# Experts' weights split into halves inside the experts' stage instead of inside self-attention

## The chip, the cores and the metric

The kernel runs on one core of one Trainium2 chip. The time is the device's time in microseconds for one execution of the whole program. A core has five engines that work side by side, each through its own list of instructions in order: TensorE (PE, matrix products; PEld is its loading of weights), VectorE (DVE), ScalarE (ACT), GpSimd (POOL) and SyncE (SP, which only issues DMA transfers). They wait for each other through semaphores. An instruction that waits holds up all that stand behind it on its engine.

## The reference

One block of a Perceiver with 32 sequences of 64 tokens of width 256, so 2048 tokens in all:

```python
x = x + xattn(layernorm(x), ctx, ctx, mask)      # 16 heads, 1601 keys per sequence
x = x + attn(layernorm(x))                       # causal self-attention over 64 tokens, with a gate per token
x = x + ffn(layernorm(x))                        # router over 8 experts, the best 2 per token

# ffn: logits over E = 8 experts from a small attention, top 2, softmax over the two, and for each expert
h1 = x_rep @ w1[e].T                             # w1[e]: (2 * 704, 256)
a, g = jnp.split(h1, 2, axis=-1)
he = silu(a) * g @ w2[e].T                       # w2[e]: (256, 704)
# out[token] = sum over its two experts of score * he
```

All arrays are float32.

## The kernel before

The program has three blocks, each with an own list of work for every engine and a common end: cross-attention, self-attention, and router with experts. All matrix products with large operands run in float16 with each operand kept as two halves: a high one (the number rounded to float16) and a low one (what the rounding left). A product takes three matmuls, high by high, high by low, low by high (`PARTS`).

**Self-attention** has no loops: the order of each engine's steps is written out in lists (`SELF_PE`, `SELF_ACT`, `SELF_DVE`, `SELF_POOL`, `SELF_SP`, L138 to L167), where a name is a kind of step and a number its index. Three banks of PSUM go round among the steps of PE in the order of `SELF_PE`. The stage begins with the last sequence of cross-attention (ZS, ZE, ZL, ZW: scores, exponentials, low halves, values; ZN: its norm), then for chunks of 512 tokens: statistics and normalising (ST, N, XN), transposes (X, XC), projections (Q, K, V, with QH, QL, KH, KL for their halves), stacking by DMA (SQ, SK), a maximum over scores (MX, RM, T, MC, SH), scores and exponentials (S, E), values (W, O), output (A, AC, WO, R: residual added), statistics of the result (SU, NU), its normalising (XU), transposes (TU, CU), the router's projection (RT, RC), and stores of the result and of the normalised rows (AS, XS).

Into these lists the halving of the experts' weights is woven. There are 8 experts and 3 pieces for each, 24 in all: w1 in two pieces, w2 in one. SP loads a piece as float32 (WL, `load_whole`), ACT makes its high half times 64 (HI, L1247), DVE its low half (LW, L1159), and SP stores both halves into a buffer `wsp` in HBM (WS, L1030).

**Router** (L1516 on): DVE works out the two experts of each token and the slot of each in a sorted list of 39 half tiles of 128 rows; each expert's rows are a run of slots. `tei` holds the expert of each half tile. This is a chain on DVE with short products on PE.

**Experts.** The 39 half tiles make 24 tiles (`NT`), 15 of two halves (a pair, 256 rows) and 9 of one (lone, 128 rows). `COUNT` gives how many: lone are tiles 0, 3, 6, 9, 12, 14, 17, 20 and 23. For tile i:
- SP reads the tile's expert from `tei` and loads that expert's halves from `wsp` to `w1p` and `w2p`, of which there are three (`WB`), once tile i - 3 is done with them (`load`, L1445).
- GpSimd gathers the rows of the tile from HBM by an indirect DMA per half tile (`gather`, L1479), two tiles ahead, and adds the result rows to the output in HBM by an indirect DMA with addition per half tile (`scatter`, L1488). A scatter waits until the tile before it has landed (`sc_done`), since rows may repeat.
- PE turns the rows (`turn_rows`), then does the up-projection in three groups u = 0, 1, 2 (`up`, L1755; 24, 24 and 18 matmuls of 256 or 128 columns) and the down-projection (`down`, L1767; 18 matmuls of 256 columns per half tile).
- ACT takes silu of one half of a group (`silu`), DVE multiplies (`gates`, L1647 to L1650, into `he`, two buffers), ACT makes the high half of the product (`high_product`, L1715), DVE the low half (`low_product`, L1630, in `hep`).
- DVE scales the result rows (`keep_y`, L1659).

PE's order for tile i is `up(i, 0)`, `turn_rows(i + 1)`, `up(i, 1)`, `down(i - 1)`, `up(i, 2)`. A group g = 3 i + u of `up` waits for the gates of group g - 2, `gates` of group g for the low product of group g - 2, and `down(i)` for all three low products of tile i. GpSimd's order for step i is `gather(i + 2)`, `scatter(i - 1)`; DVE's is `gates(i, 0)`, `low_product(i - 1, 2)`, `gates(i, 1)`, `low_product(i, 0)`, `low_rows(i + 1)`, `keep_y(i - 1)`, `gates(i, 2)`, `low_product(i, 1)`.

## Time and profile before

| | us |
|---|---|
| median of 3 runs | 1886.67 (1884.86 to 1888.04) |
| the profiled execution, its own time | 1884.02 |
| its span, first to last instruction | 1882.2 |
| PE busy in the span | 1736.2 (92%) |
| DVE busy | 1387.1 (74%) |
| ACT busy | 1307.0 (69%) |
| GpSimd busy | 1293.4 (69%) |

The profile is of one execution. A page divides the span in 40 slices of 47 us and gives the busy tenths of each engine. Groups of instructions are told by line, engine and operation; the time of idleness before an instruction is put down to what ended it. Matmuls are pipelined, so that the time of one is longer than the step from one to the next. "Granted clock" is the share of full speed that TensorE's clock had, 1.0 being 2.4 GHz and 0.5 being 1.2 GHz.

### The profile page before, as it was taken

What the parts mean: (1) busy time and instruction counts of PE and PEld (TensorE: products, weight loads), DVE (VectorE), ACT (ScalarE), POOL (GpSimd) and SP (SyncE); (2) the same over time, 40 slices, a digit from 0 to 9 for tenths busy, and PEclk for the clock granted to TensorE, in tenths of its full rate; (3) what the DMA queues carried; (4) which work ended last, traced back from release to release, by engine and by line L of the source; (5) the groups of instructions that cost most, each with busy time, mean ns of one, the idle gap of its engine ahead of it and who ended that gap; (6) DMA issues with size and microseconds to landing.
All of it is one profiled execution on the core that took longest, in us unless ns stands there. A gap on an engine that the chain in (4) does not pass through costs nothing. (4 is left out here: it accounts for less than half of the span.)

```text
span 1882.2 us, 59167 instructions
## 1 busy us (share of the span) xinstructions
PE 1736.2 (92%) x24673; PEld 1146.0 (61%) x24673; DVE 1387.1 (74%) x3579; ACT 1307.0 (69%) x1610; POOL 1293.4 (69%) x669
## 2 busy tenths in 40 slices
PE   6899999999999999999999999999778993699996
PEld 3566666666666666666666666666534672588885
DVE  7788888888888888888888888788766566544443
ACT  5588788888878888878888878888664442233332
POOL 3488888898888888898898888888652100243442
PEclk9999999999999999999999999999898785799998
DMA  8544445444445544445554545554166674688884
GB/s 274 157 119 121 128 113 156 130 127 112 131 117 151 136 129 112 131 117 146 138 132 111 132 117 142 134 138 104 51 215 203 202 236 148 241 248 254 267 245 119
DMA packets 170923, 290.83 MB, mean 155 GB/s; under 512 B 56162, under 2 KB 138466, under 8 KB 170434
## 3 DMA queue, kind: packets, MB, share of 16 engines
q1 hardware_dynamic: 163170, 276.83, 50.6%
q0 software_dynamic: 7488, 10.23, 2.7%
q8 instruction: 196, 3.21, 0.7%
q14 instruction: 69, 0.57, 0.1%
HBM read 169.80 MB, written 33.16 MB: 108 GB/s over the span
## 5 line engine op out<-in xcount | busy, mean ns | idle before, releaser
L420 POOL TENSOR_TENSOR pl<-pT,ph 128x1024 f16<-128x1024 f32 x416 | 881.7, 2132 | 188.4 <-ACT ph L462 188.2
L679 DVE CUSTOM_DVE_ANT_0 junk<-ring,mbias 128x804 bf16<-128x804 f32 x496 | 491.5, 991 | 155.7 <-issue 150.1
L460 ACT ACTIVATE pT<-score,small 128x1024 f32<-128x1024 f32 (+1 forms) x416 | 464.5, 1117 | 68.0 <-PE score L485 34.0
L462 ACT ACTIVATE ph<-score,small 128x1024 f16<-128x1024 f32 (+1 forms) x416 | 464.5, 1117 | 0.0
L883 PE MATMUL ring<-cp,wkp 128*128 128x402 f16 x1536 | 309.0, 338 | 10.2 <-DVE kst L758 3.3
L894 PE MATMUL ring<-wvp,cp 128*128 128x256 f16 (+1 forms) x2496 | 306.3, 274 | 2.9 <-DVE v L664 1.7
L894 PEld LDWEIGHTS ring<-wvp,cp 128*128 128x128 f16 (+1 forms) x2496 | 233.7, 99 | 78.4 <-issue 21.8
L623 POOL TENSOR_TENSOR cp<-cx,cp 128x804 f16<-128x804 f32 x128 | 252.9, 1996 | 21.5 <-ACT cp L792 21.5
L800 ACT ACTIVATE kh<-ring,small 128x402 f16<-128x402 f32 x256 | 155.2, 606 | 154.9 <-PE ring L883 154.9
L908 PE MATMUL ring<-kh,qm 32*128 32x402 f16 x992 | 253.1, 334 | 4.9 <-DVE mx L679 0.3
L507 PE MATMUL o_acc<-v,pl 128*128 128x33 f16 (+1 forms) x3328 | 240.2, 178 | 0.0
L502 PE MATMUL o_acc<-v,ph 128*128 128x66 f16 x2912 | 219.7, 192 | 1.4 <-POOL pl L420 1.2
L883 PEld LDWEIGHTS ring<-cp,wkp 128*128 128x128 f16 x1536 | 131.9, 98 | 134.7 <-DVE v L664 25.8
L502 PEld LDWEIGHTS o_acc<-v,ph 128*128 128x128 f16 x2912 | 179.6, 97 | 54.8 <-issue 41.7
L507 PEld LDWEIGHTS o_acc<-v,pl 128*128 128x128 f16 (+1 forms) x3328 | 211.8, 96 | 1.6 <-issue 0.8
L485 PEld LDWEIGHTS score<-qst,kst 64*128 64x128 f16 x6656 | 156.3, 97 | 49.2 <-issue 1.1
L670 DVE SCALAR_TENSOR_TENSOR kl<-ring,small,kh 128x402 f16<-128x402 f32 x256 | 160.1, 634 | 21.5 <-ACT kh L800 16.9
L481 PE MATMUL score<-delta,mbias 64*128 64x512 bf16 (+1 forms) x832 | 163.3, 389 | 12.8 <-ACT ph L462 5.7
L655 DVE CAST v<-ring 128x512 f16<-128x512 f32 (+1 forms) x217 | 140.3, 652 | 44.7 <-PE ring L894 41.3
L485 PE MATMUL score<-qst,kst 64*128 64x64 f16 x6656 | 167.0, 191 | 0.0
L1488 POOL DMA_INDIRECT acc_d<-ys,to_row x39 | 63.1, 1617 | 144.9 <-DMA acc_d<-ys,to_row 72.1
L1755 PE MATMUL score<-xp,w1p 128*128 128x256 f16 (+1 forms) x1584 | 151.2, 254 | 5.4 <-DMA w1p<-wsp 5.0
(243 smaller groups left out, 2098.5 us busy)
## 6 DMA issues: line engine op xcount, KB each, us to landing
cx<-in_ctxT SPq DMA_DIRECT2D x32, 1601.0 KB, 6.7
w1p<-wsp SPq DMA_DIRECT2D x24, 1408.0 KB, 8.0
kst<-kh SPq DMA_DIRECT2D x256, 100.5 KB, 2.9
msk<-in_mask SPq DMA_DIRECT2D x64, 400.2 KB, 5.5
kst<-kh SPq DMA_DIRECT2D x256, 99.6 KB, 2.5
wsp<-w_parts SPq DMA_DIRECT2D x24, 704.0 KB, 5.8
w2p<-wsp SPq DMA_DIRECT2D x24, 640.0 KB, 4.3
kst<-kl SPq DMA_DIRECT2D x128, 100.5 KB, 2.7
```

The source lines that it names most:

```text
L420: pool.tensor_tensor(pl[:, u].rearrange("p h q -> p (h q)"), pT[:, u], ph[:, u].rearrange("p h q -> p (h q)"), ALU.subtract).then_inc(pl_r ...
L460: act.activation(pT[0:n, u].rearrange("k (h a q) -> k a h q", a=2, q=S), scored, ACT.Exp, bias=lift[0:n, 0:1], scale=SSCALE)
L462: act.activation(ph[0:n, u].rearrange("k h (a q) -> k a h q", a=2), scored, ACT.Exp, bias=lift[0:n, 0:1], scale=SSCALE).then_inc(exp_done, 1)
L481: pe.matmul(score[0:n, 2 * slot + side, :], mbias[part, j, rows], delta[part, :], start=True, stop=False, skip_group_check=True)
L485: mm = pe.matmul(score[0:n, 2 * slot + side, S * p:S * p + S], kst[j][part, p, rows], qst[part, j, p, :], start=False, stop=True, skip_gro ...
L502: pe.matmul(o_acc[:, at:at + 2 * PW], high, vv.rearrange("k z w -> k (z w)"), start=(kt == 0 and p == 0), stop=last, skip_group_check=True)
L507: mm = pe.matmul(o_acc[:, at:at + PW], low, vv[:, 0, :], start=False, stop=last, skip_group_check=True)
L623: pool.tensor_tensor(cp[:, j, 1, :, chunk(n)], cx[:, :, chunk(n)], cp[:, j, 0, :, chunk(n)], ALU.subtract).then_inc(cl_ready, 1)
L679: dve.tensor_tensor_reduce(junk[:, n % 2], made[:, :, 0:KW], mbias[:, j, 2 * KW * half:2 * KW * half + 2 * KW].rearrange("p (c k) -> p c k ...
L883: mm = pe.matmul(ring[:, bank, 0:KW], wkp[:, z, cc, P * t:P * t + P], cp[:, j, y, cc, chunk(c)], start=(cc == 0 and z == y), stop=(cc == D ...
L894: mm = pe.matmul(ring[0:n, bank, D * half:D * half + D], cp[:, j, z, cc, P * kt:P * kt + n], wvp[:, y, cc, :], start=(cc == 0 and z == y), ...
L908: mm = pe.matmul(to[:, c, 0:KW], qm[rows, j, t], kh[rows, t, chunk(2 * half + c)], start=True, stop=True)
```

## The change

The halving leaves self-attention. The steps WL, WS, HI and LW and the buffer `wsp` go, and the five lists of self-attention are written anew in another order (three of them are shown in part). In the experts' block SP loads the tile's whole float32 weights into `w1s` and `w2s`, three buffers each. For every tile ACT and DVE make the halves: w1 in three slices of 1024, 1024 and 768 numbers per partition (`high_w1`, `low_w1`), w2 in two of 768 (`high_w2`, `low_w2`). `SPLITS` says after which group of which tile each slice is done: two slices after each group of a pair, one after each group of a lone tile, so that the slices are about one tile ahead of their use. The low halves of the products move from DVE to GpSimd, with the order shown; so do the clearing of `he` and of a rest of `w2s`. PE waits for the low halves of the weights (`w1_low`, `w2_low`) where it waited for the loads.

```diff
-PIECES = DC + 1
+STAGES = 3
+W1_PARTS = [slice(4 * P * u, min(4 * P * u + 4 * P, WP)) for u in range(UN)]
+W2_PARTS = [slice(0, UN), slice(UN, FT)]
+PIECES = [("W1", i, n) for i in range(NT) for n in range(UN)]
+for i in range(NT):
+    PIECES[5 * i + 3:5 * i + 3] = [("W2", i, 0), ("W2", i, 1)]
+SPLITS = {}
+for i in range(NT):
+    for u in range(UN):
+        at = UN + sum(len(s) for s in SPLITS.values())
+        SPLITS[i, u] = [q for q in PIECES[at:at + (COUNT[i] if i else 2)] if q[1] < i + WB - (q[0] == "W2" and u < UN - 1)]
...
-SELF_DVE = steps("ZN0 ST0 ST1 ST2 ST3 ST4 N0 ST5 ST6 ST7 ST8 ST9 ST10 ST11 ST12 ST13 ST14 N1 VV0 HS0 VV1 HS1 QL0 QL1 "
-                 "VV2 HS2 VV3 HS3 KL0 KL1 ZN1 VV4 HS4 ST15 VV5 HS5 N2 LW0 LW1 VV6 HS6 QL2 RM0 QL3 VV7 HS7 HN0 KL2 LW2 "
-                 "MC0 KL3 RM1 MC1 LW3 RM2 VV8 HS8 QL4 HR0 RM3 QL5 LW4 HQ0 KL4 VV9 HS9 VV10 HS10 VV11 HS11 LW5 MC2 KL5 "
...
+SELF_DVE = steps("ST0 ST1 ST2 ST3 N0 ZN0 ST4 ST5 ST6 ST7 ST8 ST9 ST10 ST11 N1 VV0 HS0 VV1 ST12 ST13 HS1 ST14 VV2 QL0 "
+                 "HS2 VV3 HS3 QL1 KL0 KL1 VV4 HS4 VV5 HS5 VV6 HS6 KL2 RM0 KL3 VV7 HS7 HN0 VV8 HS8 MC0 VV9 HS9 RM1 QL2 "
+                 "ZN1 QL3 MC1 RM2 ST15 VV10 HS10 MC2 N2 VV11 HR0 HS11 KL4 KL5 RM3 QL4 MC3 HQ0 QL5 RM4 MC4 O0 VV12 HS12 "
+                 "O1 VV13 HS13 R0 SU0 VV14 HS14 VV15 HS15 R1 SU1 RM5 HN1 KL6 RM6 KL7 O2 MC5 MC6 RM7 MC7 QL6 RM8 R2 SU2 "
...
+SELF_SP = steps("RO0 SQ0 SK0 SK1 SH0 RO1 SQ1 SH1 SH2 SK2 SH3 SH4 SQ2 SK3 SH5 SH6 SH7 SH8 SQ3 SH9 AS0 SH10 XS0 AS1 SH11 "
+                "XS1 SH12 SH13 SH14 AS2 XS2 SH15 AS3 XS3")
...
-                    def load_whole(q):
-
-                        e, k, j = q // PIECES, q % PIECES, q % 2
-                        after(sp, w_low, q - 1)
-                        if k < DC:
-                            sp.dma_start(w_whole[:, j], a["w1T"][e, P * k:P * k + P]).then_inc(w_in[j], 16)
-                        else:
-                            sp.dma_start(w_whole[:, j, 0:(FT - 1) * D].rearrange("p (t d) -> p t d", d=D),
-                                         a["w2T"][e, 0:(FT - 1) * P].rearrange("(t p) d -> p t d", p=P)).then_inc(w_in[j], 16)
-                            sp.dma_start(w_whole[:, j, (FT - 1) * D:WP],
-                                         a["w2T"][e, (FT - 1) * P:F].rearrange("r (h f) -> (r h) f", h=2)).then_inc(w_in[j], 16)
...
-                        elif kind == "LW":
-                            j = n % 2
-                            dve.wait_ge(w_high, n + 1)
-                            dve.scalar_tensor_tensor(w_parts[:, j, 1], w_whole[:, j], WSCALE, w_parts[:, j, 0], ALU.mult, ALU.subtract).then_inc(w_low, 1)
...
-                        elif kind == "HI":
-                            e, k, j = n // PIECES, n % PIECES, n % 2
-                            act.wait_ge(w_in[j], 16 * sum(1 if q % PIECES < DC else 2 for q in range(j, n + 1, 2)))
-                            after(act, w_out[j], 16 * (n // 2))
-                            act.activation(w_parts[:, j, 0], w_whole[:, j], ACT.Copy, scale=WSCALE).then_inc(w_high, 1)
...
+            w1s = c2.enter_context(nc.sbuf_tensor("w1s", [P, STAGES, DC, WP], F32))
+            w2s = c2.enter_context(nc.sbuf_tensor("w2s", [P, STAGES, FT, D], F32))
...
                     def load(i, e):
-                        j = i % WB
-                        after(sp, ag_done, UN * (i - WB + 1))
-                        sp.dma_start(w1p[:, j].rearrange("p c z f -> p c (z f)"),
-                                     wsp[e, 0:DC].rearrange("o c p z f -> p (o c) (z f)")).then_inc(w1_in[j], 16)
-                        after(sp, y_done, i - WB + 1)
-                        whole = wsp[e, DC].rearrange("o p z f -> (o p) z f")
-                        sp.dma_start(w2p[:, j, :, 0:FT - 1].rearrange("p z t d -> p z (t d)"), whole[:, :, 0:(FT - 1) * D]).then_inc(w2_in[j], 16)
-                        for z in range(2):
-                            sp.dma_start(w2p[0:FROWS[-1], j, z, FT - 1].rearrange("r (h f) -> r h f", h=2),
-                                         whole[:, z, (FT - 1) * D:WP].rearrange("(r h) f -> r h f", h=2)).then_inc(w2_in[j], 16)
-
-                    for j in range(2):
-                        sp.wait_ge(w_out[j], 16 * (E * PIECES // 2))
+                        j = i % STAGES
+                        after(sp, w1_low, UN * (i - STAGES + 1))
+                        sp.dma_start(w1s[:, j], a["w1T"][e].rearrange("o (c p) f -> p (o c) f", p=P)).then_inc(w1_in[j], 16)
+                        after(sp, w2_low, 2 * (i - STAGES + 1))
+                        whole = a["w2T"][e].rearrange("o f d -> (o f) d")
+                        sp.dma_start(w2s[:, j, 0:FT - 1], whole[0:(FT - 1) * P].rearrange("(t p) d -> p t d", p=P)).then_inc(w2_in[j], 16)
+                        sp.dma_start(w2s[0:FROWS[-1], j, FT - 1], whole[(FT - 1) * P:F]).then_inc(w2_in[j], 16)
+
+                    sp.wait_ge(w2_clear, 1)
                     sp.wait_ge(te_ready, 1)
...
+                    def low_product(i, u):
+
+                        g = UN * i + u
+                        pool.wait_ge(heh_ready, g + 1)
+                        if u == 0:
+                            after(pool, y_done, i - 1)
+                        w = P * COUNT[i]
+                        pool.tensor_tensor(hep[:, i % 2, 1, 2 * u:2 * u + 2, 0:w], he[:, g % 2, 0:2 * w].rearrange("p (t q) -> p t q", t=2),
+                                          hep[:, i % 2, 0, 2 * u:2 * u + 2, 0:w], ALU.subtract).then_inc(hel_ready, 1)
+
+                    pool.wait_ge(xn_stored, 16 * NCH)
+                    pool.wait_ge(acc_stored, 16 * NCH + 16)
+                    pool.memset(w2s[:, :, FT - 1], 0.0).then_inc(w2_clear, 1)
+                    pool.memset(he[:], 0.0).then_inc(he_clear, 1)
                     pool.wait_ge(rows_ready, 1)
-                    pool.wait_ge(xn_stored, 16 * NCH)
                     for i in range(2):
                         gather(i)
-                    pool.wait_ge(acc_stored, 16 * NCH + 16)
                     for i in range(NT):
                         if i + 2 < NT:
                             gather(i + 2)
                         if i > 0:
+                            low_product(i - 1, 2)
+                        low_product(i, 0)
+                        if i > 0:
                             scatter(i - 1)
+                        low_product(i, 1)
+                    low_product(NT - 1, 2)
                     scatter(NT - 1)
...
-                    dve.memset(he[:], 0.0).then_inc(he_clear, 1)
...
-                    def low_product(i, u):
-
-                        g = UN * i + u
-                        dve.wait_ge(heh_ready, g + 1)
-                        if u == 0:
-                            after(dve, y_done, i - 1)
-                        w = P * COUNT[i]
-                        dve.tensor_tensor(hep[:, i % 2, 1, 2 * u:2 * u + 2, 0:w], he[:, g % 2, 0:2 * w].rearrange("p (t q) -> p t q", t=2),
-                                          hep[:, i % 2, 0, 2 * u:2 * u + 2, 0:w], ALU.subtract).then_inc(hel_ready, 1)
+                    def low_w1(i, u):
+
+                        dve.wait_ge(w1_high, UN * i + u + 1)
+                        j, part = i % STAGES, W1_PARTS[u]
+                        dve.scalar_tensor_tensor(w1p[:, i % WB, :, 1, part], w1s[:, j, :, part], WSCALE, w1p[:, i % WB, :, 0, part], ALU.mult, ALU.subtract).then_inc(w1_low, 1)
+
+                    def low_w2(i, n):
+
+                        dve.wait_ge(w2_high, 2 * i + n + 1)
+                        j, t = i % STAGES, W2_PARTS[n]
+                        dve.scalar_tensor_tensor(w2p[:, i % WB, 1, t], w2s[:, j, t], WSCALE, w2p[:, i % WB, 0, t], ALU.mult, ALU.subtract).then_inc(w2_low, 1)
+
+                    def low_parts(i, u):
+
+                        for kind, q, n in SPLITS.get((i, u), ()):
+                            if kind == "W1":
+                                low_w1(q, n)
+                            else:
+                                low_w2(q, n)
...
+                    low_w1(0, 0)
                     low_rows(0)
+                    low_w1(0, 1)
+                    low_w1(0, 2)
                     for i in range(NT):
                         gates(i, 0)
                         if i > 0:
-                            low_product(i - 1, 2)
+                            low_parts(i - 1, 2)
                         gates(i, 1)
-                        low_product(i, 0)
                         if i + 1 < NT:
                             low_rows(i + 1)
+                        low_parts(i, 0)
                         if i > 0:
                             keep_y(i - 1)
                         gates(i, 2)
-                        low_product(i, 1)
-                    low_product(NT - 1, 2)
+                        low_parts(i, 1)
                     keep_y(NT - 1)
...
+                    def high_w1(i, u):
+
+                        j, part = i % STAGES, W1_PARTS[u]
+                        act.wait_ge(w1_in[j], 16 * (i // STAGES) + 16)
+                        after(act, ag_done, UN * (i - WB) + u + 1)
+                        act.activation(w1p[:, i % WB, :, 0, part], w1s[:, j, :, part], ACT.Copy, scale=WSCALE).then_inc(w1_high, 1)
+
+                    def high_w2(i, n):
+
+                        j, t = i % STAGES, W2_PARTS[n]
+                        act.wait_ge(w2_in[j], 32 * (i // STAGES) + 32)
+                        after(act, y_done, i - WB + 1)
+                        act.activation(w2p[:, i % WB, 0, t], w2s[:, j, t], ACT.Copy, scale=WSCALE).then_inc(w2_high, 1)
...
+                    high_w1(0, 0)
                     high_rows(0)
+                    high_w1(0, 1)
+                    high_w1(0, 2)
                     for i in range(NT):
                         for u in range(UN):
                             silu(i, u)
                             high_product(i, u)
                             if u == 0 and i + 1 < NT:
                                 high_rows(i + 1)
+                            for kind, q, n in SPLITS.get((i, u), ()):
+                                if kind == "W1":
+                                    high_w1(q, n)
+                                else:
+                                    high_w2(q, n)
...
+                        pe.wait_ge(w1_low, g + 1)
...
-                        pe.wait_ge(w2_in[i % WB], 48 * (i // WB) + 48)
+                        pe.wait_ge(w2_low, 2 * i + 2)
...
-                        pe.wait_ge(w1_in[i % WB], 16 * (i // WB) + 16)
```

## Rows read from the trace of the kernel before

**Rows 1.** The page, part 2: busy tenths and clock in 40 slices.
```profile
PE   6899999999999999999999999999778993699996
PEclk9999999999999999999999999999898785799998
```

**Rows 2.** Windows: length, busy us (instructions) by engine, clock, DMA share, GB/s.
```profile
1450.00:1500.00 50.00, 43.69 (x799) 31.45 (x797) 29.44 (x64) 25.80 (x36) 14.18 (x11) 0.79 0.66 206
...
1650.00:1700.00 50.00, 48.77 (x484) 41.15 (x482) 22.57 (x49) 18.69 (x40) 21.24 (x17) 1.00 0.87 262
```

**Rows 3.** Waits of PE, 1350 to 1560: total us, times, longest.
```profile
PE score L1283 <- DVE top L1150: 3.8, 1, 3.8
...
PE ring L1371 <- ACT turned_t L1242: 0.3, 1, 0.3
```

**Rows 4.** Groups, 1340 to 1883: count | busy us, mean ns | idle.
```profile
L1159 DVE SCALAR_TENSOR_TENSOR w_parts<-w_whole,w_parts 128x1408 f16<-128x1408 f32 x24 | 41.9, 1748 | 5.9 <-ACT w_parts L1247 5.9
...
L1247 ACT ACTIVATE w_parts<-w_whole 128x1408 f16<-128x1408 f32 x24 | 32.9, 1370 | 5.0 <-DMA wsp<-w_parts 2.7 <-DMA w_whole<-in_w1T 2.2
```

**Rows 5.** Timeline of self-attention's end: start us, us, instruction [idle before].
```profile
1562.91 1.61 DVE L1159 SCALAR_TENSOR_TENSOR w_parts<-w_whole,w_parts 128x1408 f16<-128x1408 f32 x1
...
1569.16 0.66 PE L1366 MATMUL ring<-ident,kst 128*128 128x128 f32 x2 [6.22 <-ACT kst L1238]
...
1575.52 1.62 DVE L1159 SCALAR_TENSOR_TENSOR w_parts<-w_whole,w_parts 128x1408 f16<-128x1408 f32 x1
```

**Rows 6.** Chain that ended last: start, us; L1767 is the down-projection.
```profile
1807.28 2.07 PE ring L1767 x18
...
1816.87 4.24 PE ring L1767 x36
...
1826.96 4.42 PE ring L1767 x36
...
1838.16 2.07 PE ring L1767 x18
```

**Rows 7.** Waits of PE in the experts' stage, 1616 to 1871.
```profile
PE ring L1767 <- DVE hep L1630: 6.4, 8, 2.1
```

**Rows 8.** Timeline of GpSimd: L1488 scatters, L1479 gathers.
```profile
1678.73 1.62 POOL L1488 DMA_INDIRECT acc_d<-ys,to_row  x1 [5.47 <-DVE ys L1659]
...
1683.84 0.99 POOL L1479 DMA_INDIRECT xs<-xn_d,from_row  x1 [0.30 <-issue]
1690.01 1.84 POOL L1488 DMA_INDIRECT acc_d<-ys,to_row  x1 [5.18 <-DMA acc_d<-ys,to_row]
...
1699.87 1.57 POOL L1488 DMA_INDIRECT acc_d<-ys,to_row  x1 [4.81 <-DMA acc_d<-ys,to_row]
```

**Rows 9.** Groups by shape: 512 wide products on DVE and on GpSimd.
```profile
L1630 DVE TENSOR_TENSOR hep<-he,hep 128x512 f16<-128x512 f32 x45 | 30.7, 682 | 0.0
...
L1083 POOL TENSOR_TENSOR v<-v,gate 128x512 f32<-128x512 f32 x8 | 8.1, 1041 | 4.1 <-ACT gate L1225 4.1
```

**Rows 10.** Timeline: a halving on DVE among products on GpSimd.
```profile
1399.97 2.35 POOL L1067 TENSOR_TENSOR hd<-hd,lng 128x1024 f32<-128x1024 f32 x1 [19.82 <-ACT hd L1213]
...
1401.12 2.68 DVE L1159 SCALAR_TENSOR_TENSOR w_parts<-w_whole,w_parts 128x1408 f16<-128x1408 f32 x1 [0.96 <-ACT w_parts L1247]
...
1402.40 3.61 POOL L1068 TENSOR_TENSOR hd<-hd,lnb 128x1024 f32<-128x1024 f32 x1
```

**Rows 11.** Timeline of the first tiles of the experts.
```profile
1617.66 1.50 PE L1755 MATMUL score<-xp,w1p 128*128 128x128 f16 x24 [1.71 <-DMA w1p<-wsp]
...
1625.30 4.46 PE L1755 MATMUL score<-xp,w1p 128*128 128x256 f16 x24 [3.34 <-DMA w1p<-wsp]
...
1642.24 4.40 PE L1767 MATMUL ring<-w2p,hep 128*128 128x256 f16 x36
...
1647.84 1.62 POOL L1488 DMA_INDIRECT acc_d<-ys,to_row  x1 [7.61 <-DVE ys L1659]
```

**Rows 12.** Window of 3 us: PE busy, clock, DMA share, GB/s.
```profile
1626.00:1629.00 3.00, 3.00 (x17) 0.50 0.99 395
```

More of the change, by code:

```diff
@@ L363, in program @@
             ao = [last("ao0", [P, HT, D]), kst2[0][:].rearrange("p h k -> p (h k)").bitcast(F32)[:, 0:HT * D].rearrange("p (t d) -> p t d", d=D)]
-            w_whole = last("w_whole", [P, 2, WP])
-            w_parts = last("w_parts", [P, 2, 2, WP], F16)
             FIRST2 = [(wq2[:], a["aWq"]), (wk2[:], a["aWk"]), (wvd[:, :, 0:D], a["aWv"]), (wvd[:, :, D:D + DP], a["dp_w1"]),
@@ L377, in program @@
             first2_in, consts2_in, rows2_in = sem("first2_in"), sem("consts2_in"), sem("rows2_in")
-            w_in, w_out = [sem(f"w_whole_in{j}") for j in range(2)], [sem(f"w_parts_out{j}") for j in range(2)]
-            w_high, w_low = sem("w_high_parts"), sem("w_low_parts")
             stats_made, moments_made = sem("stats_made"), sem("moments_made")
@@ L1422, in program @@
             iota_in = sem("iota_in")
-            w1_in, w2_in = ([sem(f"{n}{j}") for j in range(WB)] for n in ("w1_in", "w2_in"))
+            w1_in, w2_in = ([sem(f"{n}{j}") for j in range(STAGES)] for n in ("w1_in", "w2_in"))
+            w1_high, w1_low, w2_high, w2_low, w2_clear = (sem(n) for n in ("w1_high", "w1_low", "w2_high", "w2_low", "w2_clear"))
             he_clear = sem("he_clear")
```

15 lines of the change are left out of this document (3 added, 12 removed), and 36 rows, old and new, of tables (SELF_ACT, SELF_DVE, SELF_PE, SELF_SP).

## The prediction, made before the changed kernel was seen

> **What bounds the kernel now.** I read the page first, its slices of PE and of the clock: PE is full until slice 28, patchy with a lowered clock in slices 29 to 34, full again in 35 to 39 [rows 1]. The windows then name the stretches that the change touches [rows 2]: self-attention (about 1347 to 1578 us), where in one window of 50 us PE works 43.7 and DVE 29.4 at a clock of 0.79, so that no engine is full; the router (to about 1617), a serial chain that the change leaves alone; and the experts' stage (1617 to 1870), where PE works 48.8 of 50 us at the full clock. So an edit in self-attention pays only where PE's chain was waiting for it, and one in the experts' stage pays or costs as it moves PE.
>
> In self-attention PE waits 28 us between 1350 and 1560, in 16 pieces behind DVE and ACT [rows 3], and at the end it idles 6.2 us before the last normalised rows [rows 5]. The 24 halvings of weights, 1.75 us on DVE and 1.37 us on ACT, stand in the same queues [rows 4].
>
> In the experts' stage I take the chain of waits in its last part, where it runs through PE [rows 6]. Tiles come as lone, pair, pair. From 1807.28 to 1838.16 one such period takes 30.9 us. From the end of one down-projection to the start of the next PE has 6.8 us of work if the tile is lone (1831.38 to 1838.16), 7.5 us if it is a pair after a lone one (1809.35 to 1816.87), and 5.85 us if it is a pair after a pair (1821.11 to 1826.96). Only the last holds a wait, for DVE's low product (8 times in the stage, 6.4 us) [rows 7].
>
> GpSimd is the engine to look at next. A pair's scatter with the pair's gather behind it takes 1678.73 to 1684.83, 6.1 us, of which 1.3 us are one gather and 1.9 one scatter with their gaps; the next scatter starts when the one before has landed, at 1690.01, and the one after that at 1699.87: 11.3 and 9.9 us from start to start [rows 8].
>
> **The change, part by part.**
>
> *Self-attention without the weights.* DVE loses 24 x 1.75 = 42 us, ACT 24 x 1.37 = 33 us [rows 4]; SP loses their loads and stores and the waits in front of them, behind which the stacks and shifts of q and k queue. The order of the whole stage is new, so the gain can't be read off one wait. Ends: nothing (the new order loses elsewhere what it frees), and all 28 us of waits, the 6.2 at the end and the pieces below, 40 us. I take half of the 28, 14. In the last 17 us four pieces lie on the chain [rows 5]: the halving at 1562.91 in front of the last addition (1.6), one on ACT in front of the next normalised row (1.4), the one at 1575.52, after which the block ends (1.6), and the clearing of he on DVE, which goes to GpSimd (0.9). With them it is -20 us, range -40 to 0.
>
> *Start of the experts.* The weights of the first tile land as now; the bytes are the same, whole floats for two halves. But a slice of 1024 numbers then goes through ACT (1.37 x 1024/1408 = 1.0 us) and DVE. DVE's price: 0.68 us for 512 numbers [rows 9] and 1.61 for 1408 [rows 5] make 1.21 for 1024 and 0.95 for 768. First matmul: some 2.9 later than 1617.66, with the low rows between. Tile 1's first slice stands on DVE behind tile 0's three slices, its gates and both parts of its w2; adding up that queue from 1617.7 I reach 1632 for tile 1's first up, which now starts at 1625.30 [rows 11]: +7.
>
> *Halving inside the stage.* A tile costs DVE 2 x 1.21 + 3 x 0.95 = 5.3 us and ACT about 4.5. A period of three tiles uses 14.0 us of DVE and 11.6 of ACT now (22.57 and 18.69 of 50 us [rows 2]); without the low products (5.3) and with the halvings it is 24.6 and 25.1 of 30.9. I cost them at nothing as busy time; as a queue they are a rival below. PE's new wait for the halved weights is two tiles behind their place in DVE's order. Of the floats there are three stages, each free once halved, so a load starts earlier than now; DMA is at 0.87 [rows 2], and I expect no wait for it.
>
> *Low products on GpSimd.* This term decides. GpSimd takes 1.04 us for 512 numbers [rows 9], so 1.2 with the hand-over for a pair and 0.65 for a lone tile. Busy time is no trouble (15 us of scatters and gathers and 9 of products in 30.9). The place is: after scatter(i-1) come low(i,1), gather(i+3) and low(i,2), and only then may PE start down(i); and scatter(i-1) waits until the result of down(i-1) is kept. From down to down there is thus a ring through GpSimd: keep and hand-over 1.2 us (1642.24 + 4.40 to 1647.84 [rows 11]) or 0.8 after a lone tile, scatter, gather, two low products.
> - Pair after pair: 1.2 + 6.1 + 2.4 = 9.7 against 5.85 on PE: +3.9. Six tiles with a pair to gather: 23.
> - Lone: 1.2 + (6.1 - 1.3) + 1.3 = 7.3 against 6.8: +0.5, seven tiles: 3.5.
> - Pair after lone: 0.8 + (6.1 - 1.9) + 2.4 = 7.4 against 7.5. But the lone tile's scatter would start 9.0 us after the pair's before it (7.3 + 2.1 of down + 0.8 - 1.2), and now it takes 9.9 to 11.3 until that one has landed; it is 0.9 to 2.3 late, say 1.6, and low(i,1) stands behind it: +1.5, five tiles: 7.5.
> - Tiles 13 and 22 and the gathers of 11 and 12, which differ from the pattern: 5.
>
> Together 39 us. At the end down(23) waits for low products behind scatter(22): +2.
>
> *Both engines at SBUF.* GpSimd's 1024 wide product at 1399.97 takes 2.35 us, the one after it 3.61, and DVE's halving begun between them at 1401.12 takes 2.68 instead of 1.61 [rows 10]. They take turns: each waits for the rest of the other's instruction. In the new stage 5.3 us of halvings per tile meet three low products. For those on the ring I take 0.5 us for each of 20 tiles, 10 us; ends 0, and a whole halving's 1.1 us each, 22.
>
> The Trainium skill ("SBUF — State Buffer", the reading of its diagram) says that the ports that VectorE and GpSimd share are an exclusive lock, held for the whole instruction, also against a VectorE operation with two SBUF inputs. It speaks against low products beside halvings: by the rule the 10 us stand in the sum, without it they go. The trace agrees, with 1.26 us more in the one row of [rows 10] and 1.07 in the other.
>
> *Clock.* PE idles 3.3 us before 1625.30; the window from 1626 shows 0.50, the 1.2 GHz level, and 24 matmuls take 4.46 us, where at the rate of the 36 in 4.42 us they take 2.95 [rows 6, 11, 12]. The six long stalls are of 4.5 us or so with the wait that is there now: 6 x 1.5 = 9 us at most, none at least; I take 5.
>
> **Sum.** Experts: 7 + 39 + 2 + 10 + 5 = +63. Self-attention -20. Net +43 on the profiled execution's 1884.0 (span 1882.2): 1927. That execution is 2.7 us below the median shown; beside the range this is nothing, and I leave it.
>
> **Rivals.**
> - *GpSimd has room after all.* The low products are done before PE asks, PE keeps its 30.9 us, and only the start and the end remain: 1884 - 20 + 9 = 1873, or 1860 if self-attention gives 33. For it: GpSimd is busy 21 of 50 us [rows 2]. Against it: the ring holds no idle time, every link is a row. It decides if scatter, gather and two low products after a pair take under 4.7 us instead of 8.5. 0.16.
> - *DVE as the bound.* GpSimd's ring is shorter than I think, but the halvings, 1.2 us each between gates, stretch every period by 1 to 2 us, 8 periods: 1884 - 20 + 9 + 11 = 1884. For it: 24.6 of 30.9 busy. Against it: PE asks for a gate only two groups of matmuls later. 0.09, over both signs.
> - *Self-attention gives nothing, or the turns at SBUF and the clock cost their upper ends.* 1884 + 63 = 1947, or 1927 + 12 + 4 = 1943; with both 1963. For it: DVE was not full in the stage, and halvings stand just where low(i,1) comes. 0.20.
>
> **How the numbers follow.** My case has 0.55 and by itself 1903 to 1942. A difference within 0.2% (1883 to 1890) can't be told from none. Slower: 0.55 + 0.20 + 0.02 = 0.77; faster: 0.16 and 0.03 of the second rival = 0.19; same 0.04. The range 1874 to 1960 leaves out most of the first rival below and the worst sum above.
>
> **What would show it.** In the profile after: PE's waits at down for GpSimd's low product, some 4 us in every pair after a pair, 35 to 60 in the stage; the period lone, pair, pair at 36 to 39 us for 30.9; tile 1's first up about 7 us later after the load of tile 0; GpSimd low products of 1.1 us and some of 1.5 to 2.3, and halvings on DVE above 1.21; the clock at half in short stretches of the stage; self-attention about 20 us shorter. I am wrong if PE waits for the low product under 15 us in the stage, if its waits are for the halved weights instead, or if self-attention moves by less than 5 or more than 40.

## The result, and the profile after

The changed kernel takes 1956.15 us (median of 4 runs, 1954.61 to 1960.46) against 1886.96 of before on the same chip: a ratio of 1.0373, interval [1.0357, 1.0389]. It is 69 us slower. I had forecast 1927, and 1956 lies near the upper end of my range. The profiled execution has a span of 1953.5 us (before 1882.2).

The page's slices of the changed kernel, to be read against [rows 1]: counted from 0, the router's two low slices, 33 and 34 before, are now 31 and 32, but from slice 33 on PE is at 7 tenths (5 in the last slice) where before it was at 9 from slice 35 on, and the clock is at 8 tenths where it was at 9.

```profile
PE   6899999999999999999999999997999367777775
PEclk9999999999999999999999999998998678888887
```

Two windows of the changed kernel (length, busy us and instructions of PE, PEld, DVE, ACT, GpSimd, then clock, DMA share, GB/s), against [rows 2]. Self-attention: PE 48.98 for 43.69. Experts: PE 38.70 for 48.77, and no other engine is above 28 of 50, so what is missing looks like order, not capacity.

```profile
1450.00:1500.00 50.00, 48.98 (x1090) 35.68 (x1088) 28.89 (x102) 19.51 (x32) 4.49 (x5) 0.86 0.25 77
1650.00:1700.00 50.00, 38.70 (x317) 29.39 (x318) 27.13 (x40) 27.11 (x45) 27.30 (x22) 0.84 0.61 181
```

I cut the kernel at the router's first product on DVE: it starts at 1579.01 us before and, in the timeline of the changed kernel,

```profile
1533.02 1.23 DVE L1506 TENSOR_TENSOR pr<-mixed 128x1024 f32<-128x1024 f32 x1 [0.32 <-PEq L979]
```

So all up to the end of self-attention is 46 us shorter (I had 20; over the ten experiments with the new order the same start lies between 1531.3 and 1539.6, so 39 to 48), and from there to the end it is 1953.5 - 1533.0 = 420.5 us for 303.2: 117 longer (I had 63). PE's longest wait in self-attention, of those that were up to 3.8 us [rows 3], is now 1.8.

```profile
PE ring L1289 <- DVE hd L1116: 1.8, 1, 1.8
```

PE's waits in the experts' stage of the changed kernel (total, times, longest), for the 6.4 us of [rows 7]:

```profile
PE ring L1790 <- POOL hep L1470: 63.3, 20, 6.2
PE score L1778 <- DVE w1p L1615: 29.3, 12, 5.8
PE score L1778 <- DVE xp L1635: 4.4, 1, 4.4
```

The ring through GpSimd, in the timeline of the changed kernel at a pair after a pair, the place of [rows 8] (start, duration, engine; in brackets the idle time before and what ended it). The scatters come at 1659.71 and 1661.64, the product low(i,1) next, then two gathers, then low(i,2) and low(i+1,0), which share a row. When the first of these two is done, PE starts down(i), after 5.82 us of idleness and more slowly: 6.57 us for 36 matmuls that took 4.40 [rows 11], with a granted clock of 0.63 in the window from 1669 to 1676. From one tile's first scatter to the next, 1677.32 - 1659.71, it is 17.6 us, for 11.3 and 9.9 in [rows 8].

```profile
1659.71 1.63 POOL L1460 DMA_INDIRECT acc_d<-ys,to_row  x1 [7.23 <-DVE ys L1657]
1661.64 1.56 POOL L1460 DMA_INDIRECT acc_d<-ys,to_row  x1 [0.30 <-issue]
1662.67 2.25 POOL L1470 TENSOR_TENSOR hep<-he,hep 128x512 f16<-128x512 f32 x1
1665.08 1.01 POOL L1451 DMA_INDIRECT xs<-xn_d,from_row  x1 [0.16 <-issue]
1666.39 1.93 POOL L1451 DMA_INDIRECT xs<-xn_d,from_row  x1 [0.30 <-issue]
1668.33 1.79 POOL L1470 TENSOR_TENSOR hep<-he,hep 128x512 f16<-128x512 f32 x2
1677.32 1.62 POOL L1460 DMA_INDIRECT acc_d<-ys,to_row  x1 [7.20 <-DVE ys L1657]
```
```profile
1669.56 6.57 PE L1790 MATMUL ring<-w2p,hep 128*128 128x256 f16 x36 [5.82 <-POOL hep L1470]
```

DVE beside it: while the first halving below runs to 1663.90, GpSimd's product stands until 1664.92, and the second gather takes 1.93 us for the first one's 1.01 where the halving at 1666.23 lies over it.

```profile
1662.96 0.94 DVE L1621 SCALAR_TENSOR_TENSOR w2p<-w2s,w2p 128x768 f16<-128x768 f32 x1
1666.23 1.22 DVE L1615 SCALAR_TENSOR_TENSOR w1p<-w1s,w1p 128x1024 f16<-128x1024 f32 x1
```

### The profile page after: what moved, and what is told of

The parts are those of the page before. It is cut to its first block and busy times, and to the rows that moved or that the text cites. A ratio compares the mean times of both kernels' runs of the same rounds, so it can differ in the third digit from the quotient of the medians.

```text
span 1953.5 us, 59362 instructions
## 1 busy us (share of the span) xinstructions
PE 1753.1 (90%) x24673; PEld 1146.8 (59%) x24673; DVE 1441.6 (74%) x3602; ACT 1370.4 (70%) x1706; POOL 1387.3 (71%) x743
## 3 DMA queue, kind: packets, MB, share of 16 engines
q1 hardware_dynamic: 155234, 242.22, 43.2%
## 5 line engine op out<-in xcount | busy, mean ns | idle before, releaser
L1778 PE MATMUL score<-xp,w1p 128*128 128x256 f16 (+1 forms) x1584 | 159.9, 262 | 33.7 <-DVE w1p L1615 29.3
L671 DVE SCALAR_TENSOR_TENSOR kl<-ring,small,kh 128x402 f16<-128x402 f32 x256 | 160.2, 634 | 21.6 <-ACT kh L801 16.6
L1460 POOL DMA_INDIRECT acc_d<-ys,to_row x39 | 70.7, 1813 | 138.3 <-DVE ys L1657 128.7
L1778 PEld LDWEIGHTS score<-xp,w1p 128*128 128x128 f16 x1584 | 133.9, 101 | 56.3 <-issue 40.9
```

Of the source, the lines that this page charges most:

```text
L1778: mm = pe.matmul(score[:, 2 * (g % 2) + bank, at], w1p[:, i % WB, c, z, P * block:P * block + P], xp[:, i % 2, y, c, 0:w], start=(c == 0 a ...
```

## The experiments

Each kernel ran beside the kernel before on the same chip, and ratios are to it. The experiments come from three chips, on which the kernel before took 1887.3, 1886.8 and 1887.8 us. "Experts' stretch" is always the span less the start of the router's first product.

### Each part alone

**low_on_dve**: the changed kernel with the low products back on DVE, at their places of before.

```diff
-                        low_product(i, 0)          # GpSimd, as all of them
+                    for i in range(NT):            # DVE
+                        gates(i, 0); low_product(i - 1, 2); low_parts(i - 1, 2)
+                        gates(i, 1); low_product(i, 0); low_rows(i + 1); low_parts(i, 0); keep_y(i - 1)
+                        gates(i, 2); low_product(i, 1); low_parts(i, 1)
```

> The changed kernel with one part undone: the low halves of products are made on DVE again, at the places they had before; halving stays in the experts' stage, self-attention keeps its new order. GpSimd then has only gathers and scatters. Theory (the ring through GpSimd sets the experts' pace): PE's waits for GpSimd's low product, 63 us, go; DVE then has 30 of every 31 us to do, so PE waits for it some 10 to 35 us in the stage instead; time 1860 to 1890. Rival (the halvings in the queues of DVE and ACT set the pace, and GpSimd only shows it): DVE gets more to do, so the time stays at 1956 or rises.

Measured: 1885.33 us, 0.999 [0.9969, 1.0012], as the theory had it. PE's waits for DVE are 41 us, more than the 10 to 35 that I expected.

```profile
PE score L1777 <- DVE w1p L1600: 29.0, 13, 5.0
PE ring L1789 <- DVE hep L1623: 12.1, 8, 2.3
```

**gpsimd_only**: the kernel before with nothing but the low products on GpSimd, in the order of the change.

```diff
+                            low_product(i - 1, 2)  # GpSimd, before's kernel
+                        low_product(i, 0)
+                        if i > 0: scatter(i - 1)
+                        low_product(i, 1)
```

> The kernel before with one part of the change alone: low products on GpSimd in the order of the changed kernel, no halvings in the experts' stage. Theory (the ring alone, without turns at SBUF): the forecast's term of 39 us and the 2 at the end, low products of 1.05 us with none above 1.2; time 1920 to 1940; a period lone, pair, pair of 36 to 38 us. Rival (the ring costs only because halvings and low products take turns at SBUF): 1887 to 1900.

Measured: 1944.15 us, 1.0289 [1.0252, 1.0325]: the theory's side, but 4 us above its range, since I had left out the slower matmuls (below). The mean record of a 512 wide product is 1379 ns, not 1.05 us.

```profile
PE ring L1767 <- POOL hep L1498: 49.6, 21, 4.9
```

What follows: the experts' stretch is 303.2 us with neither part, 350.4 with the halvings alone, 359.5 with GpSimd alone, 420.5 with both: +47, +56, and 14 more for having both. PE's own account, its waits and the time of its matmuls, adds up to each of them within 2 us. The busy time of its matmuls is in the groups (count | busy us, mean ns | idle before), of the kernel before and then of the changed one:

```profile
L1755 PE MATMUL score<-xp,w1p 128*128 128x256 f16 x990 | 116.1, 275 | 3.3 <-DMA w1p<-wsp 3.3
L1767 PE MATMUL ring<-w2p,hep 128*128 128x256 f16 x585 | 70.5, 273 | 6.4 <-DVE hep L1630 6.4
L1755 PE MATMUL score<-xp,w1p 128*128 128x128 f16 x594 | 37.6, 219 | 2.0 <-DMA w1p<-wsp 1.7 <-DVE he L1650 0.3
L1767 PE MATMUL ring<-w2p,hep 64*128 64x256 f16 x117 | 19.4, 272 | 0.0
```
```profile
L1778 PE MATMUL score<-xp,w1p 128*128 128x256 f16 x990 | 122.7, 283 | 23.3 <-DVE w1p L1615 23.3
L1790 PE MATMUL ring<-w2p,hep 128*128 128x256 f16 x585 | 91.5, 323 | 63.3 <-POOL hep L1470 63.3
L1778 PE MATMUL score<-xp,w1p 128*128 128x128 f16 x594 | 39.6, 226 | 10.4 <-DVE w1p L1615 6.0 <-DVE xp L1635 4.4
L1790 PE MATMUL ring<-w2p,hep 64*128 64x256 f16 x117 | 21.8, 299 | 0.0
```

The four sum to 243.6 us before and 275.6 after. With the same rows of the two experiments:

| us more than before | halvings alone | GpSimd alone | both |
|---|---|---|---|
| waits for low products (6.4 before) | 5.7 | 43.2 | 56.9 |
| waits for halved weights (5.0 for loads before) | 24.0 | -1.9 | 24.3 |
| waits for turned rows, first rows, gates (2.0 before) | 3.6 | -1.7 | 2.4 |
| the same matmuls, slower | 13.4 | 15.1 | 32.0 |
| sum | 46.7 | 54.7 | 115.6 |
| experts' stretch | 47.2 | 56.3 | 117.3 |

**old_order**: the changed kernel with the five lists of self-attention in the order of before, the steps WL, WS, HI and LW struck out.

```diff
-SELF_PE = steps("ZS0 ZS1 ZS2 ZS3 X0 ZW0 ZW1 X1 ZS4 V0 V1 ZS5 ZW2 Q0 V2 V3 ZS6 Q1 ...
+SELF_PE = steps("ZS0 ZS1 ZS2 ZW0 ZS3 ZS4 ZW1 ZS5 ZW2 ZS6 ZW3 X0 X1 ZW4 ZS7 V0 V1 ...
```

> The changed kernel with self-attention's order taken from the kernel before, its steps for the weights struck out. Theory (freed DVE and ACT time is what self-attention gained, the order is worth little): router's first product within 8 us of 1533; time 1956 to 1964. Rival (the new order is at least half of the 46 us): router's first product at 1553 or later, time 1975 or more.

Measured: 1983.86 us, 1.0514 [1.0497, 1.0532]. The router starts at 1564.62, for 1579.01 before and 1533.02 after: taking the weights out gives 14 us, the new order 32. Of the 14 some us are uncertain: gpsimd_only, whose self-attention is that of the kernel before, starts its router at 1583.95. My theory, that the order is worth little, fell. From 1340 us to the router's first product PE is busy 195.4 of 239.0 us before (clock 0.83), 195.4 of 224.6 with the old order (0.84) and 180.9 of 193.0 with the new one (0.91). So without the weights only idle time went, and of the new order's 32 us some 17 are idle time and 15 are the same matmuls at a higher clock. In the window from 1450 PE works 44.96 us with the old order, hardly more than before, and 48.98 with the new one:

```profile
1450.00:1500.00 50.00, 44.96 (x917) 32.68 (x914) 22.49 (x62) 17.89 (x28) 9.11 (x10) 0.83 0.18 52
```

### Where the products stand in GpSimd's order

**gather_out_of_ring** and **gather_kept_first** keep all low products on GpSimd and only change its order for step i.

```diff
-gather(i + 2); low(i - 1, 2); low(i, 0); scatter(i - 1); low(i, 1)      # the change
+low(i - 1, 2); low(i, 0); low(i, 1); gather(i + 2); scatter(i - 1)      # gather_out_of_ring
+gather(i + 2); low(i - 1, 2); low(i, 0); low(i, 1); scatter(i - 1)      # gather_kept_first
```

> The changed kernel with GpSimd's list in another order: for tile i low(i-1,2), low(i,0), low(i,1), gather(i+2), scatter(i-1). Between a scatter and PE's next down-projection only one low product is left of two and a gather. Theory: the ring after a pair shortens from 9.7 to about 6 us plus the turns at SBUF, so stalls of some 4.5 to 6 us go to 1 to 2 and with them most of the half clock; 45 to 75 us less than the changed kernel, 1882 to 1911. Rival (halvings set the pace): less than 15 us, above 1940.

Measured: 1929.74 us, 1.0227 [1.021, 1.0245].

```profile
PE score L1778 <- DVE w1p L1615: 25.5, 10, 4.9
PE ring L1790 <- POOL hep L1470: 21.6, 8, 4.3
PE o_acc L1764 <- DMA xs<-xn_d,from_row: 15.9, 7, 7.9
PE ring L1764 <- DMA xs<-xn_d,from_row: 10.3, 6, 2.4
```

> All low products on GpSimd, as in the changed kernel, but GpSimd's order for step i is gather(i+2), low(i-1,2), low(i,0), low(i,1), scatter(i-1): only low(i,1) leaves the ring between two scatters, the gather stays in it. My theory (the ring scatter, low, gather, low sets the pace, each link by its own time): one low product of 1.5 us with its turns less per link against the changed kernel, some 20 links, so 1915 to 1935 us; PE's waits for turned rows, which the run with the gather moved had (26 us), are gone, and its waits for the low product are between that run's 22 and the changed kernel's 63 us. Rival: what counts is that DVE and GpSimd hold each other up, wherever the low products stand; then it is within 8 us of the 1930 of the run with the gather moved, and PE waits for DVE's halves of w1 as long as there (25 us or more).

Measured: 1932.99 us, 1.0241 [1.0197, 1.0285].

```profile
PE ring L1790 <- POOL hep L1470: 47.4, 17, 5.9
PE score L1778 <- DVE w1p L1615: 25.2, 12, 5.3
```

The ring is real: with two links out of it, PE's wait at the down-projection goes from 63.3 to 21.6 us, with one of them out to 47.4. But 42 us less of waiting gave 26 of time, under my 45, because 26.2 us came back as waits for turned rows, for which PE had not waited at all in the changed kernel; against that the matmuls of the four groups took 9.6 us less. For the second kernel the times of theory and rival overlap and 1933 fits both; the waits are as the theory has them, and the 25 us for halved w1 as the rival has them. It settles only that both costs are there.

**third_low_on_dve** and **third_low_on_dve_gather_first** put low(i,2) back on DVE, between its two slices.

```diff
+low(i, 0); low(i, 1); gather(i + 2); scatter(i - 1)      # GpSimd, third_low_on_dve
+gather(i + 2); low(i, 0); low(i, 1); scatter(i - 1)      # GpSimd, third_low_on_dve_gather_first
+gates(i, 2); slice; low(i, 2); slice                     # DVE, both
```

> low(i,0) and low(i,1) on GpSimd, low(i,2) on DVE between its two halvings of the group; GpSimd's order low(i,0), low(i,1), gather(i+2), scatter(i-1). No low product is then between a scatter and the next down-projection. Theory (ring): PE's waits for a low product of GpSimd go to under 10 us, what is left are waits for turned rows and for DVE's halves of w1, 1890 to 1915 us. Rival (turns at SBUF, and DVE full): DVE has 3 x 0.7 us more per period than with all on GpSimd, the w1 waits grow to 35 us or more, and the time stays at 1920 to 1935.

Measured: 1923.11 us, 1.0188 [1.0166, 1.021].

```profile
PE o_acc L1779 <- DMA xs<-xn_d,from_row: 24.9, 9, 8.7
PE ring L1779 <- DMA xs<-xn_d,from_row: 20.9, 9, 6.2
PE score L1793 <- DVE w1p L1613: 20.2, 10, 4.9
```

> The same split of the low products, with GpSimd's order gather(i+2), low(i,0), low(i,1), scatter(i-1). Theory: the waits for turned rows of the run with the gather behind the low products go, nothing else changes much, 5 to 15 us less than that run: 1885 to 1905. Rival: the turned rows are late for another reason (the gathers themselves are stretched by DVE), and the two are within 5 us.

Measured: 1876.58 us, 0.9951 [0.9932, 0.997]: 0.5% under the kernel before, the first of these kernels that is below it clear of the interval.

```profile
PE score L1793 <- DVE w1p L1613: 25.5, 13, 5.2
PE ring L1779 <- DMA xs<-xn_d,from_row: 5.6, 4, 2.4
PE o_acc L1779 <- DMA xs<-xn_d,from_row: 5.2, 3, 2.5
```

The waits for GpSimd's low products are gone in both. In the first the time was the rival's, but not by the rival's mechanism: the w1 waits did not grow, the turned rows came late. The second, with one step moved, gains 46.5 us where I expected 5 to 15. The timeline of the first shows why: the gathers of a tile are issued at 1670.53 and 1671.85, two scatters directly behind them, and PE, idle for 6.20 us, turns the rows at 1678.81, 5.7 us after the second gather's instruction has ended. In GpSimd's order a gather behind low(i,1) waits for the gates of the tile, though its rows need nothing of them.

```profile
1670.53 1.02 POOL L1452 DMA_INDIRECT xs<-xn_d,from_row  x1 [0.16 <-issue]
1671.85 1.29 POOL L1452 DMA_INDIRECT xs<-xn_d,from_row  x1 [0.30 <-issue]
1673.45 1.62 POOL L1461 DMA_INDIRECT acc_d<-ys,to_row  x1 [0.30 <-issue]
```
```profile
1678.81 1.11 PE L1779 MATMUL ring<-ident,xs 128*128 128x128 f32 x4 [6.20 <-DMA xs<-xn_d,from_row]
```

**one_low_on_gpsimd**: only low(i,0) there, the others on DVE at their places of before.

> Only low(i,0) on GpSimd (order gather(i+2), low(i,0), scatter(i-1)), low(i,1) and low(i,2) on DVE at their places of before. Theory for the run with all low products on DVE (1885 us): DVE was the bound there, 29.9 of 30.9 us per period of three tiles, and PE waited 29 us for halved w1 and 12 us for low products. With 1.7 us less per period on DVE, times 8, 10 to 15 us less: 1870 to 1878, faster than both kernels. Rival: the turns at SBUF eat what DVE gains (8 halvings of 24 per period of GpSimd's products stretched by 1 us or so), and it stays at 1883 to 1892.

Measured: 1888.86 us, 1.0012 [0.9995, 1.003]. The rival's time, though by another size than it had: of the 14 us that DVE was spared (15 products of 682 ns and 9 of 416) it lost 9.5 in its halvings of w2, 1148 ns for the 951 of low_on_dve, 48 times, and PE's waits hardly changed (26.9 us for w1 for 29.0, 12.4 for low products for 12.1).

```profile
L1618 DVE SCALAR_TENSOR_TENSOR w2p<-w2s,w2p 128x768 f16<-128x768 f32 x48 | 54.1, 1148 | 0.0
```

### Where the slices stand in DVE's order

**w1_slice_earlier** is third_low_on_dve_gather_first with two slices swapped for every tile, **w1_earlier_and_ahead** has one slice more of lead besides, **w1_ahead_keep_between** keeps the result rows between two slices too, and **low_on_dve_w1_earlier** is low_on_dve with the swap.

```diff
-... W1(i, 2), W2(i, 0), W2(i, 1), W1(i + 1, 0), W1(i + 1, 1) ...
+... W1(i, 2), W2(i, 0), W1(i + 1, 0), W2(i, 1), W1(i + 1, 1) ...
-        SPLITS[i, u] = [q for q in PIECES[at:at + (COUNT[i] if i else 2)] ...
+        SPLITS[i, u] = [q for q in PIECES[at:at + (COUNT[i] if i else 2 + (u == UN - 1))] ...   # and ahead
-low_parts(i, 0); keep_y(i - 1)
+slice; keep_y(i - 1); slice                                                                     # keep between
```

> The best version so far (low(i,0), low(i,1) on GpSimd behind the gather, low(i,2) on DVE; 1876.6 us) with one swap in the order of the halved slices, everywhere: the first slice of w1 of the next tile goes before the second half of w2 of this tile, which PE asks for two groups of matmuls later. In that version PE waits 25.5 us for w1's low half, 13 times, at the first pair after a lone tile nearly each time (1.67, 1.67, 3.04, 2.87, 3.35) and 5.2 at the start. Theory (the slice is late only by its place in DVE's order, about one slice of 1.2 to 2.2 us): these waits fall to 10 to 15 us and the time to 1862 to 1870. Rival (DVE is full there, the slice is late because the whole queue is): the wait turns up at gates or turned rows, and it stays within 4 us of 1876.

> The swap, and one slice more of lead: tile 0's last group is followed by three slices instead of two, so every later slice is one place ahead. Theory: what the swap leaves of the waits for w1 goes too, but the start pays one slice (1.2 us); 1858 to 1868, the wait for w1 under 8 us. Rival (DVE full): no gain over the swap alone, or some us worse from slices in front of gates.

> The kernel of the run with the swap and the lead, and the result rows kept (keep_y(i-1)) between the two slices behind group (i,0) instead of behind both, so that the scatter starts up to 1.2 us earlier, and with it the next gather. Theory: of PE's waits for turned rows (10.8 us in 7 pieces) half go, 3 to 8 us less than that run. Rival: behind a pair the down-projection ends later than the first slice, DVE stands still in front of keep_y with the second slice behind it, and the time rises by 5 us or more.

> All low products on DVE (the run of 1885 us, GpSimd with scatters and gathers alone) with the same swap of slices. If the place of the slice is what costs, it gains 8 to 12 us here too (1873 to 1878); if DVE is full, where it has 5.3 us more per period than with all on GpSimd, it gains under 4 us. The difference between this gain and that of the same swap with GpSimd's help tells how near DVE is to being the bound.

| | us | ratio, interval | experts' stretch | PE waits for w1 | for turned rows |
|---|---|---|---|---|---|
| third_low_on_dve_gather_first | 1876.58 | 0.9951 [0.9932, 0.997] | 340.0 | 25.5 | 10.8 |
| w1_slice_earlier | 1870.25 | 0.9909 [0.988, 0.9939] | 330.9 | 15.3 | 11.5 |
| w1_earlier_and_ahead | 1874.22 | 0.993 [0.9913, 0.9947] | 335.7 | 5.4 | 16.4 |
| w1_ahead_keep_between | 1866.69 | 0.9893 [0.9871, 0.9915] | 328.5 | 4.2 | 16.6 |
| low_on_dve | 1885.33 | 0.999 [0.9969, 1.0012] | 350.4 | 29.0 | 0.7 |
| low_on_dve_w1_earlier | 1874.82 | 0.9923 [0.9906, 0.994] | 336.2 | 22.0 | 0.5 |

The swap gives 6 us with GpSimd's help (1870.25, at the edge of the 1862 to 1870 that I expected) and 10.5 without, so the slice was late by its place, and DVE was not full in either; my reading of low_on_dve as bound by DVE fell. The 10.5 us are clear of the noise; for the 6 us the intervals of the two ratios just touch, and what carries them is the trace: PE's waits for the first slice of w1 at tiles 16, 19 and 22 were 3.04, 2.87 and 3.35 us and are 0.92 to 0.93. The further lead takes the rest of the w1 waits away and gains nothing: PE waits 5 us longer for turned rows and 5.6 for gates behind the slices. I had expected 1858 to 1868, and that was wrong. Keeping the rows earlier brings 7.5 us (here too the intervals just touch), but the waits for turned rows, by which I had expected it, did not move; PE's waits for gates went from 5.6 to 2.3, and the router started 5.7 us earlier in that profile (1531.28 for 1537.02) though nothing before it differs, so part of the gain may be none. The median is the best of all kernels: 20 us under the kernel before, 89 under the change.

```profile
PE score L1794 <- DVE w1p L1613: 4.2, 3, 3.1
PE score L1794 <- DVE he L1661: 2.3, 3, 1.5
```

Even here the experts take 328.5 us for 303.2; what makes the kernel faster is self-attention alone.

## Why the prediction was right or wrong

**Direction and cause: right, with one of my own signs against it.** The likeliest case, the ring through GpSimd, is what happens. Of the rivals, "GpSimd has room" is excluded by gpsimd_only, "self-attention gives nothing" by the 46 us, and "DVE as the bound" by low_on_dve_w1_earlier, where DVE has more to do than in the changed kernel and the experts' stretch is 84 us shorter. But I had called myself wrong if self-attention moved by more than 40 us, and it moved by 46. The period lone, pair, pair, which I had at 36 to 39 us, is 38.3 us in gpsimd_only (from down(3) at 1672.44 to down(6) at 1710.72) and 44.4 in the changed kernel (1684.11 to 1728.48).

**Ring, +39 and +2 at the end: right, case by case.** gpsimd_only shows 43.2 us more of waits for low products, by this part alone. From the end of its down(1), 1649.51, to the start of down(2) it is 9.6 us, where I had 9.7. The waits are 4.35 to 4.38 us at five pairs after a pair (I had 3.9 on top of the 0.6 of before), 0.55 to 0.57 at six lone tiles (0.5), 1.12 to 2.35 at five pairs after a lone tile (1.5), and 4.88 for 2.08 before the last down-projection (+2). Only tiles 11, 12, 13 and 22, outside the pattern, were clearly too low: I had some 5 us for them, and they wait 10.2.

```profile
1650.71 1.63 POOL L1488 DMA_INDIRECT acc_d<-ys,to_row  x1 [4.60 <-DVE ys L1664]
1659.12 5.99 PE L1767 MATMUL ring<-w2p,hep 128*128 128x256 f16 x36 [4.37 <-POOL hep L1498]
```

**Turns at SBUF, +10: right in size, but not where I had put them.** The waits for low products grow by another 13.7 us when the halvings are there. In the place shown above the ring takes 11.05 us (from the end of the down-projection before, 1658.51, to the start of this one, 1669.56) for the 9.6 of gpsimd_only: the product behind the scatters ends 1.72 us after them for 1.19, and the second gather lasts 1.93 us for 0.99. So 0.5 of the 1.4 us stand in a low product, as I had it, and 0.9 in a gather, which I had counted at its time alone. The halvings suffer too: 1024 numbers take 1392 ns on the mean beside GpSimd's products and 1214 without them, 768 take 1084 for 951; together 15 us on DVE. The same rows of the changed kernel show 1472 ns for GpSimd's 512 wide product, for the 1041 of [rows 9]; but in gpsimd_only, where no halving runs, it is already 1379, and the product's record begins inside the scatter's (1662.67 in one that ends at 1663.20), so this mean isn't a measure of the turns.

```profile
L1470 POOL TENSOR_TENSOR hep<-he,hep 128x512 f16<-128x512 f32 x45 | 64.8, 1472 | 20.2 <-ACT hep L1729 19.9
L1615 DVE SCALAR_TENSOR_TENSOR w1p<-w1s,w1p 128x1024 f16<-128x1024 f32 x48 | 66.2, 1392 | 2.1 <-ACT w1p L1700 2.1
```

**Start, +7: right.** From the router's first product to tile 1's first up it is 46.3 us before (1625.30 - 1579.01) and 52.7 after (1585.75 - 1533.02): 6.4 more. Tile 0's first matmul is 2.8 us later on the same count (1574.45 - 1533.02 for 1617.66 - 1579.01), where I had 2.9.

```profile
1585.75 4.28 PE L1778 MATMUL score<-xp,w1p 128*128 128x256 f16 x24 [5.04 <-DVE w1p L1615]
```

**Halving inside the stage, cost 0: the first step that failed.** I wrote "I cost them at nothing as busy time" and took PE's wait for the halved weights to be two tiles behind their place in DVE's order. In the changed kernel these waits are 24.3 us more than the loads' were; with the first rows' and less the start's 6.4 that is some 20 us in the stage. The lead was no two tiles. A lone tile is followed by three slices and a pair by six, while every tile needs five; tiles 12, 13 and 14 (lone, pair, lone) bring 12 for 15, and from there on the slices are further behind. W1(16, 0), W1(19, 0) and W1(22, 0) then stand behind the last gates of the tile in front, so that PE has nothing left to do when DVE begins them: 15.3 of the 29.3 us are waits at these three tiles (4.74, 4.74 and 5.83), and 5.0 are at the start. At tiles 14, 17, 20 and 23 the slice stands after gates(i, 1), the low rows and the second half of w2 of the tile in front, with one down-projection and one group of lead, and PE waits 2.3 us or less.

```profile
1854.27 4.84 PE L1778 MATMUL score<-xp,w1p 128*128 128x256 f16 x24 [4.74 <-DVE w1p L1615]
```

The swap of two slices alone takes 10 of 25.5 us away.

**Clock, +5: the second.** I counted six stalls of 1.5 us. The same matmuls take 32.0 us more in the changed kernel, 15.1 in gpsimd_only. There are not six stalls but 20 at the down-projection and 12 at the weights. The row above (1669.56) has 6.57 us after 5.82 of idleness, and 5.99 us stand after only 2.19; after 1.20 a lone tile's 18 matmuls take 2.24, for 2.23 in the kernel before, so nothing is lost there:

```profile
1684.11 2.24 PE L1790 MATMUL ring<-w2p,hep 128*128 128x256 f16 x18 [1.20 <-POOL hep L1470]
1696.90 5.99 PE L1790 MATMUL ring<-w2p,hep 128*128 128x256 f16 x36 [2.19 <-POOL hep L1470]
```

Of the changed kernel's down-projections of 36 matmuls twelve stand behind a stall (1.99 to 6.22 us), and each of them takes 5.77 to 7.09 us for 4.40. A stall of some 2 us does not always cost this: in gpsimd_only 4.41 us stand after 2.02, 2.25 and 2.35. I had the clock beside the ring as a small term of six stalls; it should have been counted at every pair that waits.

**Self-attention, -20: the third.** It is -46, and my end of the range, 40, didn't hold it. What I summed, weights taken out of the queues, is worth 14 by old_order; I had no term for the order itself, worth 32 (25 to 33 with the spread above), since I read only PE's waits. PE was also busy at a lowered clock, 43.7 of 50 us at 0.79 [rows 2], and some 15 of the 32 us are this, by the windows under old_order.

The errors stand against each other: the experts' growth was 54 us too low and self-attention's gain 26 us too low. That 1956 lies inside the range is in part luck: had self-attention gained only my 20, the changed kernel would have taken some 1982, outside it.

## What to carry to other kernels

Before work is moved to an engine that also issues gathers and scatters, write out its list and see which entries lie between a result and the next request of the bound engine: here the gathers' place behind or ahead of two products was worth 46 us. It was worth this only with low(i,2) off GpSimd: with all low products there the same two places measured 1929.74 and 1932.99 us, since ahead of low(i-1,2) the gather stood in the ring. A cheap slice of preparation is priced by its place in the queue against the time of its first use, not by the engine's busy share. And stalls of some us on TensorE are to be counted with the slower matmuls behind them: here for each us of new waiting there came another 0.4 (32 us for 84, and 15.1 for 39.6 and 13.4 for 33.3 with one part alone). With shorter stalls it was less, 5.3 us for 30 in third_low_on_dve_gather_first.

## What was unexpected of the hardware

GpSimd's indirect DMA instructions are stretched by DVE's halvings too. The mean scatter takes 1617 ns in the kernel before and 1593 in gpsimd_only, where DVE halves nothing in the stage, and 2015 in low_on_dve, where GpSimd has no products at all; the gathers 1090, 1045 and 1316. The single rows of low_on_dve from 1600 to 1880 show that it is the halvings: seven scatters and nine gathers run clear of them, in 1.55 to 1.62 and 0.98 to 1.02 us, also where one of DVE's low products lies over them; the 32 and 24 over which a halving lies take 2.11 and 1.45 on the mean. In third_low_on_dve the means are 2575 and 1454 ns.

```profile
L1488 POOL DMA_INDIRECT acc_d<-ys,to_row x39 | 62.1, 1593 | 125.8 <-DVE ys L1664 94.0 <-DMA acc_d<-ys,to_row 27.2 <-issue 4.6
```
```profile
L1460 POOL DMA_INDIRECT acc_d<-ys,to_row x39 | 78.6, 2015 | 167.4 <-DVE ys L1652 146.6 <-DMA acc_d<-ys,to_row 12.5 <-issue 8.3
```

The Trainium skill ("SBUF — State Buffer", the reading of its diagram) names a VectorE operation with two SBUF inputs as a holder of the shared ports only against a GpSimd operation that reads SBUF. For the products the trace agrees: the product at 1662.67 beside a halving ends 0.5 us later behind its scatters than the one of gpsimd_only. That the indirect DMAs are held up as well, the scatters by 0.4 us each on the mean, the runs show beside it. Which read of theirs it is wasn't tried.
